# First self-attention: a unit's weighted values issued as one burst ahead of the next projection

**Profile.** One profiled execution on the slowest core, in us unless ns is written; L12 is line 12 of the kernel. 1 busy time (PEld: TensorE's weight loads), 2 busy tenths in 40 slices (PEclk: granted clock), 3 DMA queues, 4 the chain that ended last, 5 costly groups with the idle time before them and its releaser, 6 DMA issues.

```text
span 430.7 us, 7702 instructions; the slowest of 8 cores (426.7 to 430.7 us)
## 1 busy us (share of the span) xinstructions
PE 403.5 (94%) x2833; PEld 295.1 (69%) x2840; DVE 304.3 (71%) x795; ACT 246.1 (57%) x596; POOL 102.1 (24%) x165
## 2 busy tenths in 40 slices
PE   5899999999999999998889889999999989998984
PEld 2775666666666656655567779788898877875752
DVE  2487769867687888867863355798898896684444
ACT  3324756575856756675673353765775773744540
POOL 1332101011010200005600243425525532303013
PEclk9999999999999999999998999999999998989998
DMA  7941000051000000509100201000000212000000
GB/s 203 318 135 49 2 2 2 1 86 27 2 0 2 2 0 2 137 12 326 41 3 10 90 1 26 11 16 0 2 0 2 62 51 66 2 0 2 0 0 24
DMA packets 7832, 18.48 MB, mean 43 GB/s; under 512 B 1821, under 2 KB 3252, under 8 KB 7156
## 3 DMA queue, kind: packets, MB, share of 16 engines
q1 hardware_dynamic: 7796, 18.00, 14.4%
HBM read 17.73 MB, written 0.26 MB: 42 GB/s over the span
## 4 chain that ended last, share of the span: by engine, by line
PE 81%; DVE 8%; ACT 4%; POOL 2%; DMA 2%; issue 2%; SPq 0%; POOLq 0%; DVEq 0%
PE a_ps_s L741 16%; PE a_ps_o L830 15%; PE a_ps_s L808 12%; PE t_ps_c L1405 7%; PE t_ps_w L1383 6%; PE t_ps_a L261 5%; ACT a_probs L925 2%; PE t_ps_w L1392 2%; DMA a_xt<-in_xt 2%; PE t_ps_h L1431 2%; PE t_ps_c L1451 1%; PE t_ps_x L1312 1%; DVE a_v_s L997 1%; PE l_ps L2009 1%; PE a_ps_s L327 1%
## 5 line engine op out<-in xcount | busy, mean ns | idle before, releaser
L925 ACT ACTIVATE a_probs<-a_probs,a_negmax 128x1024 f32<-128x1024 f32 (+7 forms) x128 | 97.9, 765 | 63.1 <-DVE a_negmax L983 62.3
L983 DVE CUSTOM_DVE_ANT_0 a_probs<-a_ps_s,a_hide 128x1024 f32<-128x1024 f32 (+7 forms) x128 | 88.7, 753 | 10.8 <-PE a_ps_s L808 10.6
L830 PE MATMUL a_ps_o<-a_probs,a_v_s 128*32 128x512 f32 (+3 forms) x768 | 72.5, 501 | 2.9 <-DVE a_v_s L997 2.9
L808 PE MATMUL a_ps_s<-a_qs,a_ks 64*128 64x512 f32 (+3 forms) x576 | 59.4, 351 | 1.0 <-DVE a_negmax L983 0.5
L808 PEld LDWEIGHTS a_ps_s<-a_qs,a_ks 64*128 64x128 f32 x576 | 46.4, 185 | 19.5 <-issue 14.6
L830 PEld LDWEIGHTS a_ps_o<-a_probs,a_v_s 128*32 128x32 f32 x768 | 20.7, 111 | 35.1 <-issue 28.1
L741 PE MATMUL a_ps_s<-a_x_hi,a_w_hi 128*128 128x512 f32 (+1 forms) x66 | 28.9, 438 | 4.4 <-DVE a_x_lo L604 4.4
L1549 ACT ACTIVATE t_pr<-t_ps_w,t_mx 128x78 f32<-128x78 f32 x128 | 28.7, 370 | 6.2 <-DVE t_mx L1673 6.1
L1405 PE MATMUL t_ps_c<-k_vw,t_pt 128*128 128x256 f32 (+1 forms) x140 | 31.4, 379 | 0.0
L261 PE MATMUL t_ps_a<-k_wc,t_heads 128*128 128x256 f32 x128 | 30.0, 381 | 0.0
L1405 PEld LDWEIGHTS t_ps_c<-k_vw,t_pt 128*128 128x128 f32 (+1 forms) x140 | 26.6, 190 | 4.5 <-issue 0.5
(11 more groups left out here) (235 smaller groups left out, 787.7 us busy)
## 6 DMA issues: line engine op xcount, KB each, us to landing
x_wkv<-in_wkv SPq DMA_DIRECT2D x3, 768.0 KB, 5.5
a_w<-in_a_w SPq DMA_DIRECT2D x8, 256.0 KB, 8.7
x_wkv<-in_w_t SPq DMA_DIRECT2D x2, 1024.0 KB, 12.9
a_wv<-in_a_wv SPq DMA_DIRECT2D x4, 256.0 KB, 9.6
x_wq_t<-in_wq_t SPq DMA_DIRECT2D x1, 1024.0 KB, 4.8
x_wout<-in_wout SPq DMA_DIRECT2D x1, 1024.0 KB, 7.7
k_wc<-in_wc SPq DMA_DIRECT2D x1, 1024.0 KB, 10.5
t_xb<-in_x SPq DMA_DIRECT2D x4, 256.0 KB, 3.3
```

Source lines behind the costliest of these rows:

```text
L808: mm = pe.matmul(ps_s[:, h, at:at + hi - lo], ks[rows, m % 2, a, keys], qs[m % 2][rows, b, lo:hi], start=(a, b) == (0, 0), stop=a == 1)
L830: mm = pe.matmul(ps_o[rows, lo:hi], v_s[:, i % 2, k, rows], probs[:, i % 2, c // 2, at:at + hi - lo], start=j == 0, stop=last)
L925: nc.scalar.activation(probs[:, i % 2, h, lo:lo + n], probs[:, i % 2, h, lo:lo + n], ACT.Exp, bias=negmax[:, m % 2, j, h:h + 1], scale=-1. ...
L983: nc.vector.tensor_tensor_reduce(probs[:, i % 2, h, lo:lo + n], ps_s[:, h, lo:lo + n], hide[:, 0:n], -DH ** -0.5, 3.4e38, ALU.add, ALU.min ...
```

**Starting point.**

- median of 3 runs: 433.64 us (432.39 to 488.02)
- the profiled execution: 432.64 us, span 430.7 us
- spans of the eight cores: 426.7 to 430.7 us
- granted clock of the cores: 0.976 to 0.985
- TensorE matmuls busy: 403.5 us (94%)
- TensorE weight loads busy: 295.1 us (69%)
- VectorE busy: 304.3 us (71%)
- ScalarE busy: 246.1 us (57%)
- TensorE's share of the chain that ended last: 81%

**Computes.**

```python
q = jnp.einsum('bld,hdk->bhlk', source, Wq) + bq[None, :, None, :]      # 16 heads of 64
k = jnp.einsum('bld,hdk->bhlk', source, Wk) + bk[None, :, None, :]
v = jnp.einsum('bld,hdk->bhlk', source, Wv) + bv[None, :, None, :]
scores = jnp.einsum('bhqd,bhkd->bhqk', q, k) / math.sqrt(dk)
mask = jnp.triu(jnp.full((Ln, Ln), -jnp.inf, dtype=scores.dtype), k=1)
attn = jax.nn.softmax(scores + mask, axis=2)
out = jnp.einsum('bhqk,bhkd->bhqd', attn, v)
...
x = _layernorm(x + _L0_attn_ref(x, ...), axis=-1)
x = _layernorm(x + _L0_xattn_ref(x, ctx_768, ...), axis=-1)
x = _layernorm(x + _L0_ffn_ref(x, L0_ffn_w1, L0_ffn_w2), axis=-1)
...
```

**Modification.**

`weigh` loses its argument `part` and issues all key tiles of a unit in one call. It is called once, after the scores and ahead of the projection; the second call behind the projection is gone. The matmuls, their operands and the semaphores that they signal stay; the two waits of the first half (`v_ready`, `done`) now stand ahead of the whole. ScalarE, VectorE, GpSimd and the transfers are not touched.

```diff
-            def weigh(i, part):
+            def weigh(i):
 
                 m, p = i // UNITS, i % UNITS
-                if part == 0:
-                    pe.wait_ge(v_ready, i + 1)
+                pe.wait_ge(v_ready, i + 1)
                 if i == 0:
                     pe.wait_ge(ready.taken, 6)
-                if p == 0 and m > 0 and part == 0:
+                if p == 0 and m > 0:
                     pe.wait_ge(done, m)
                 tiles = list(enumerate(zip(TILES[p], PLACES[p])))
-                for k, (kt, place) in tiles[part * len(tiles) // 2:(part + 1) * len(tiles) // 2]:
+                for k, (kt, place) in tiles:
...
                 if i > 0:
-                    weigh(i - 1, 0)
+                    weigh(i - 1)
                 if p == 2:
                     for half, (g, part) in enumerate(values_parts(m)):
                         bank_free(i, half)
                         project_values(g, part)
...
-                if i > 0:
-                    weigh(i - 1, 1)
                 if m == NB - 1:
```

**Predicted.** TensorE's bursts back to back were taken to bound the kernel; nineteen borders would win 2.9 us and waits in seven pairs lose 3.5 us, no change to speak of: 433.8 us, range 430.5 to 437.5.

**After the run.** Run time went up by 0.54%.

The changed kernel takes 435.92 us (median of 7 runs, 435.1 to 459.36) against 433.64 us for the kernel before (also the median of 7): the ratio is 1.0054, with a 95% interval of 1.0034 to 1.0075. That is half a per cent slower, 2.3 us. Some executions of every kernel are slower by some per cent on one die, at a lower granted clock (459.36 us here); they count in the medians, and the ratios are of the others. The time lies in the range of the prediction, 2.1 us above its 433.8.

What follows compares the result with a forecast made beforehand.

Steps and rivals of the forecast that it cites:

- The sum: Whole kernel: nineteen borders win 2.9 us, seven pairs times 0.5 us lose 3.5 us, giving 433.8 us.
- The bound: In the stretch read, TensorE's bursts back to back (scores, weighted values, projection) are the whole chain of waits.
- The saving of a border between two bursts: In 19 units one burst border goes; about 0.15 us of each burst is fixed, 2.9 us in all.
- The wait in p = 1: After p = 0's late take, the weighing waits some 0.4 us for copied heads (139.17) and scaled values (139.03).
- The tail of the scores: Low part ends 1.5 us behind the projection's end; scores ahead of the tail take some 1.6 us: just covered.
- The wait in p = 2 for the scaled values: After p = 1's projection, scaled values move to 147.07 against a weighing free at 147.04: about 0.1 us.
- the strong way to the slower side: ScalarE's later fourth exponential makes VectorE late, so the scores' tail waits too: 444 us; over 2% slower, chance 0.05.
- the 11 us: Loss on the strongest slower way: 0.8 us more in each of 14 units, some 11 us, so 444 us.

**Why the prediction came out as it did.**

The forecast was no change to speak of, 433.8 us, 0.2 above the kernel before. The kernel became 2.3 us slower, inside the range. The main cause: a projection is handed on to the next scores in two steps, ScalarE takes it out of PSUM (the take) and VectorE then forms its low part, the remainder that the take leaves. The half weighing that stood between a projection and the next scores was cover for this hand-over. Without it TensorE waits twice in every pair of heads, 0.42 us in p = 1 and 0.30 us in p = 2, against 0.34 us that the longer bursts save. That is 0.40 us a pair, 24.71 to 25.11, and 2.8 us over the stage on the two cores compared. With both hand-overs shortened (ScalarE's takes behind its fourth exponential, and VectorE's second low part formed for 128 columns in place of 512, so that a part of the work is left out) the same bursts need 24.43 us a pair, and the kernel takes 430.78 us, 0.6% less than before.

**The sum.** The terms were 2.9 us won and 3.5 us lost. They add up to 0.6 us, so 434.2 us and not 433.8; the forecast lies 0.4 us below its own terms.

**The bound.** TensorE's bursts back to back set the time of this stage. Right for the first six pairs: a change that moves no work off or onto TensorE was paid or charged in its gaps alone, and the projections kept their 8.96 us a pair within 0.02. In the seventh pair the chain leaves TensorE for ScalarE and VectorE, for 7 us before the change and for 9 after.

**The saving of a border between two bursts, 0.15 us each.** Nearly right. A burst that follows its scores at once takes 2.72 us, where two halves took 2.85 or 2.86, so a border is worth 0.13 to 0.14; the kernel that joins the halves in the values' unit alone saves 0.15 us a pair. A burst that had to wait takes longer, 2.78 us against 1.85 + 1.00, so all three together saved 0.34 in place of 0.45. The Trainium skill says in "TensorEngine Tiling (Array Packing)", Key Properties, that a change of the tiling mode drains TensorE. The trace is in keeping with it: the projections load 128 columns over the whole array and the weighings four strips of 32, the joined burst saves one such change, and 0.14 us is won. That the change of mode is what costs the 0.14 us, and not another part of starting a burst, was not tested.

**The wait in p = 1, some 0.4 us.** The forecast had ScalarE's fourth exponential, the copy of the heads and the scaled values late behind the take. Right in size and in mechanism: 0.42 us. The late take pushes the fourth exponential behind the projection's end, and it holds up the scaled values (ready at 114.93 us) and the copy of the heads (115.07). Moving the copy away gave back 0.22 us and left the values as the wait; moving the exponential ahead of the takes took both out of the chain. What the prediction did not see is that a third wait, for the low part, lies at nearly the same place, 0.16 us once the others are gone.

**The tail of the scores, "just covered".** The tail is the last piece of the scores, which has to wait for the low part. This is the step that failed, a term put at nothing. The low part was put right, 1.5 us behind the projection's end (120.94 to 122.45). The cover was put at 1.6 us, the time that the scores ahead of the tail keep the matmuls busy. But the tail has to start with a weight load, and the loads of the scores ahead were through at 122.35: 1.41 us behind the projection's end, not 1.6. The tail's first load came at 122.56, 0.11 us after the low part. At the pace of the kernel before, 30 loads in 2.36 us, it would have come at about 122.29 (an estimate), so it was some 0.27 us late. The scores of this unit take 2.73 us for 2.43, 0.30 us more, every pair; with the short low part they take 2.41. The Trainium skill has in "TensorE: Matmul & The Clock Gate", Part 2, that weight loads are pulled ahead of matmuls in flight, so that the next weights load while the last matmul runs. The trace agrees: in the projection ahead a load of 0.19 us starts at 120.33, while the matmul of 0.39 us that started at 120.32 runs.

**The wait in p = 2 for the scaled values, 0.1 us.** The times it was read from, 147.07 against 147.04, give 0.03. The wait is there, but under the one for the low part: with that one gone, the weighing started 0.04 us after its scores and took 0.07 us longer, some 0.1 us in all. What was charged here was the 0.30 us of the tail.

So the two losses came to 0.72 us a pair and not 0.5, and the saving to 0.34 and not 0.45: +0.40 where these terms had +0.05. In five pairs that is 1.98 us and not 0.25. The seventh pair lost 0.76 us, where the terms give 0.2 (0.5 lost, two borders won). There the strong way to the slower side, delays that ScalarE and VectorE hand on, did come: the late take of the keys put off the exponentials that the next weighing waits for, and with the takes behind the fourth exponential this pair lost 0.27 us only. It came in one pair and not in all. Within the six pairs before it the delays do not add up from one unit to the next, and the 11 us stayed away. That the total lies within the range does not bear out these terms: the net of waits and saving was put at an eighth of what it is, and the few pairs and the width of the range, 3.3 us below the forecast and 3.7 above, let it pass.

**What to carry to other kernels.**

Between a producer's end and the consumer that waits for its copy-out, other work of the same engine is cover, and moving it away costs what the hand-over takes less what still stands between. Count that cover on TensorE up to the last weight load, not to the last matmul, and price the whole hand-over: each engine's queue behind the late item, too. Where the cover must go, reorder the other engines first: moving ScalarE's takes behind an exponential that was ready anyway gave back 0.34 of the 0.40 us a pair here; joining only the unit behind which ScalarE takes no projection (that of the values, which VectorE takes by itself) gave 0.15 us a pair at no loss.

**What the runs showed of the hardware.**

Joining two bursts of weighted values on TensorE saves 0.13 to 0.14 us, and entering the scores from a projection in place of a weighing changes nothing: 2.28 against 2.29 us, 2.46 against 2.46 where no wait is left.

A burst that had to wait for its operands also ran longer: 2.78 or 2.79 us for the weighing that takes 2.72 right behind its scores.

Waits that lie on one another are paid back in full only together: moving ScalarE's takes gave back 0.34 us a pair, shortening the low part 0.21, and both at once 0.68.

At the end of this stage some cores lose 1.4 to 1.7 us to the clock, others nothing, in the same execution. In the chain of waits the last weighing of the last pair takes 4.49 us on core 0 of the kernel before and 2.79 on core 2:

```profile
225.97 4.49 PE a_ps_o L830 x40
```

```profile
225.33 2.79 PE a_ps_o L830 x40
```

Core 0 of the kernel before in two stretches (us, busy us and instructions of PE, PEld, DVE, ACT and POOL, granted clock, DMA share, GB/s):

```profile
222.00:226.00 4.00, 2.90 (x32) 2.33 (x24) 2.59 (x8) 3.45 (x13) 0.82 (x2) 1.00 0.01 2
226.00:232.00 6.00, 6.00 (x52) 3.28 (x53) 0.10 (x1) 1.47 (x3) 0.00 (x0) 0.72 0.00 0
```

In the microsecond from 227 the granted clock is 0.50, so the 0.72 is a mixture of the full level, 2.4 GHz, and the half, 1.2 GHz. Core 0 of the changed kernel, whose last weighing takes 2.79 us, has 1.00 from 226 to 232. The fall stands behind a stretch in which TensorE had waited a quarter of the time for the last exponentials (2.90 of 4.00 us busy). Core 2 of the kernel before was busy for the same 2.90 us there and stayed at 1.00: the same stretch is not followed by a fall on every core.

The count of cores that paid this in the profiled executions: six of eight in the kernel before, three in the changed one, three with one burst in p = 2 alone, four with ScalarE's takes moved behind its fourth exponential, one with the short low part, one with both of these edits, none with the copy of the heads moved ahead of the takes, and none with one burst in p = 1 alone. Since the metric is the slowest core, a lower count may be a part of why the kernel with one burst in p = 2 alone and the one with both edits came out 2.7 us under the kernel before (by the ratios), where their pairs of heads account for 0.9 and 1.7 us. The record speaks in part against it. With one burst in p = 2 alone the slowest core paid as well (4.49 us), and it had started its second pair 0.5 us earlier than the slowest core before. With the copy moved no core paid, and yet the kernel is slower by 1.3 us (ratio 1.0029), which is about what its pairs account for. No run here holds the clock; the rest of the gain and what decides on which core the clock falls stay open.
